# Expert results added to the output by indirect transfers, lists by one-hot matmuls, units in two interleaved walks

## What was changed

The lists are made on chip: for each of 8 batches of 8 x 128 choices VectorE writes one-hot rows (is the choice's place in this column, in this row of the list), and TensorE multiplies them, so that the sums in PSUM are the list of tokens and the list of weights. This comes before the first shared unit. The shared units' results are stored to the output at once; a routed unit's rows are multiplied with their weights as ScalarE evicts them, and are added to the output rows in DRAM by an indirect transfer that accumulates. A unit's add waits until the unit before it has landed. Padding rows go to 256 extra rows of the output. The units are no longer taken in the order of the experts: units of even and of odd number walk through one half of the list each, and where a unit has the expert of the unit two before, the row numbers of partitions 16 to 127 are set out of bounds, so that their weights aren't fetched again.

```diff
+KEPT = 16
...
-        yg = sb("y_of_tile", [P, YW, TOPK, D])
+        HT = NT // 2
+        HOTS = TOPK * NT // HT
+        hot = sb("place_hot", [P, 2, HT, P])
+        hot_row = sb("row_hot", [P, 2, HT, 2, LR])
...
 # SyncE
-                sp.wait_ge(scattered, 16 * NT * TOPK)
-                sp.dma_start(list_i[:, :], listed.rearrange("(r p) o -> r (p o)", p=P)).then_inc(list_loaded, 16)
+                for t in range(NT):
+                    sp.wait_ge(added, t + 1)
+                    sp.dma_start(out_rows[t], acc[:, t, :]).then_inc(out_stored, 16)
                 for par in range(2):
                     sp.wait_ge(y_stored[par], 16 * UR * len(range(SU + par, UN, 2)))
-                for n in range(YW):
-                    collect(0, n)
...
 # GpSimd
                     pool.indirect_dma_start(buf[:, par, :], None, src,
-                                            bass.IndirectOffsetOnAxis(w_at[:, par, :], 0)).then_inc(got[par], 16)
+                                            bass.IndirectOffsetOnAxis(w_at[:, par, :], 0),
+                                            bounds_check=(NE + 1) * P - 1, oob_is_err=False).then_inc(got[par], 16)
...
-                for t in range(NT):
-                    for k in range(TOPK):
-                        pool.indirect_dma_start(listed, bass.IndirectOffsetOnAxis(placei[:, k, t:t + 1], 0),
-                                                ids[:, t, k:k + 1], None).then_inc(scattered, 16)
...
                     pool.wait_ge(y_at_set, g.u + 1).then_inc(pool_passed, 1)
+                    if g.first(SU + 1):
+                        pool.wait_ge(out_stored, 16 * NT)
+                    else:
+                        pool.wait_ge(y_stored[1 - g.par], 16 * UR * (g.turn + g.par)).then_inc(pool_passed, 1)
                     for h in range(UR):
                         pool.wait_ge(y_made, UR * g.u + (h + 1)).then_inc(pool_passed, 1)
-                        pool.indirect_dma_start(yr, bass.IndirectOffsetOnAxis(y_at[:, g.par, h:h + 1], 0),
-                                                y[:, g.par, h, :], None).then_inc(y_stored[g.par], 16)
+                        pool.indirect_dma_start(out, bass.IndirectOffsetOnAxis(y_at[:, g.par, h:h + 1], 0),
+                                                y[:, g.par, h, :], None, compute_op=ALU.add)\
+                            .then_inc(y_stored[g.par], 16)
 # ScalarE
-                        act.activation(y[:, g.par, h, :], dps[:, h, :], ACT.Copy).then_inc(y_made, 1)
+                        act.activation(y[:, g.par, h, :], dps[:, h, :], ACT.Copy,
+                                       scale=list_f[:, 2, bass.ds(UR * g.u + h, 1)]).then_inc(y_made, 1)
 # VectorE
+                def hots(q):
+                    par, k, t = q % 2, q * HT // NT, slice(q * HT % NT, q * HT % NT + HT)
+                    if q > 1:
+                        dve.wait_ge(list_up, q - 1)
...
+                    ids, ws = hot_row[:, par, :, 0, :], hot_row[:, par, :, 1, :]
+                    dve.tensor_tensor(ws, each(row_start[:, k, t], LR), across(row_starts, LR), ALU.is_equal)\
+                       .then_inc(hot_made, 1)
+                    dve.tensor_tensor(hot[:, par, :, :], each(column[:, k, t], P), across(columns, P), ALU.is_equal)\
+                       .then_inc(hot_made, 1)
+                    dve.wait_ge(hot_made, 4 * q + 1)
+                    dve.tensor_tensor(ids, ws, each(token_no[:, t], LR), ALU.mult).then_inc(hot_made, 1)
+                    dve.wait_ge(hot_made, 4 * q + 3)
+                    dve.tensor_tensor(ws, ws, each(wk[:, k, t], LR), ALU.mult).then_inc(hot_made, 1)
+                def lists():    # seven short operations on [128, 94]
...
+                    step(lambda: dve.tensor_tensor(kept[:, :], unit_e[:, 2:RU], unit_e[:, 0:RU - 2], ALU.is_equal))
+                    step(lambda: dve.scalar_tensor_tensor(out=w_rows[:, 2:RU], in0=kept[:, :], scalar=beyond,
+                                                          in1=w_rows[:, 2:RU], op0=ALU.mult, op1=ALU.add))
...
                 places()
+                for q in range(HOTS):
+                    hots(q)
+                lists()
...
                 slots(dve, slot)
-                dve.wait_ge(added, UR * SU)
-                for n in range(YW):
-                    total(0, n, first=True)
-                with dve.Fori(1, NT // YW) as i:
-                    for n in range(YW):
-                        total(i, n)
 # TensorE
                 pe.wait_ge(rt, 4)
+                for q in range(HOTS):
+                    pe.wait_ge(hot_made, 4 * q + 4)
+                    for t in range(HT):
+                        last = pe.matmul(xps[:, 0, 0:2 * LR], hot[:, q % 2, t, :],
+                                         hot_row[:, q % 2, t, :, :],
+                                         start=(q == 0 and t == 0), stop=(q == HOTS - 1 and t == HT - 1))
+                    last.then_inc(list_up, 1)
+                pe.wait_ge(list_made, 4)
                 turn(Unit(0, 0))
 # routing_constants
+    unused = B * S + 1 + column + P * (np.arange(LR, dtype=np.float32) % UR)[None, :]
+    order = np.arange(RU) // 2 + np.arange(RU) % 2 * ((RU + 1) // 2)
+    beyond = np.where(column < KEPT, 0, (NE + 1) * P).astype(np.float32)
```

More of the change, by code:

```diff
@@ L1460, in _, with moe_phase @@
                 logits(B - 1)
-def moe_phase(nc, a, acc, ident, cw, mask, xn, listed, yr, out):
+def moe_phase(nc, a, acc, ident, cw, mask, xn, out):
     W1 = 2 * KC * I
@@ L1475, in moe_phase @@
     UN = SU + RU
-    YW = 4
-    PLACED = 19
+    HT = NT // 2
+    HOTS = TOPK * NT // HT
     with ExitStack() as ctx:
@@ L1496, in moe_phase @@
         y = sb("y_rows", [P, 2, UR, D])
-        yg = sb("y_of_tile", [P, YW, TOPK, D])
-        consts = sb("routing_consts", [P, P + NE * NT + SU + RU + 1])
-        at = np.cumsum([0, P, NE * NT, SU, RU, 1])
-        before, same, starts, unit_no, expert_row = (consts[:, at[n]:at[n + 1]] for n in range(5))
+        hot = sb("place_hot", [P, 2, HT, P])
+        hot_row = sb("row_hot", [P, 2, HT, 2, LR])
+        parts = [P, NE * NT, SU, RU, 1, P, LR, LR, NT, 1]
+        consts = sb("routing_consts", [P, sum(parts)])
+        at = np.cumsum([0] + parts)
+        before, same, starts, unit_no, expert_row, columns, row_starts, unused, token_no, beyond = (
+            consts[:, at[n]:at[n + 1]] for n in range(len(parts)))
         ones = sb("ones", [P, P])
-        ids = sb("choice_ids", [P, NT, TOPK], I32)
-        unused = sb("unused_places", [LR, P], I32)
         tot = sb("tile_counts", [P, NE, NT])
@@ L1516, in moe_phase @@
         placei = sb("places_int", [P, TOPK, NT], I32)
+        column_i = sb("place_columns_int", [P, TOPK, NT], I32)
+        column = sb("place_columns", [P, TOPK, NT])
+        row_start = sb("place_row_starts", [P, TOPK, NT])
         wk = sb("place_weights", [P, TOPK, NT])
@@ L1520, in moe_phase @@
         w_rows = sb("weight_rows", [P, RU])
[L1521 to L1524, removed]
+        kept = sb("weights_kept", [P, RU - 2])
+        list_i = sb("list_int", [P, LR], I32)
+        token_i = sb("list_tokens_int", [P, LR], I32)
+        list_f = sb("list", [P, 3, LR])
         w_at = sb("w_at", [P, 2, 1], I32)
@@ L1533, in moe_phase @@
         const_loaded = sem("const_loaded")
-        ids_loaded = sem("ids_loaded")
         const_set = sem("const_set")
         pool_passed = sem("pool_passed")
-        emptied = sem("list_emptied")
-        unused_loaded = sem("unused_loaded")
         ranks_up = sem("ranks_up")
         rt = sem("routing_step")
-        scattered = sem("scattered")
-        list_loaded = sem("list_loaded")
+        hot_made = sem("hot_made")
         list_made = sem("list_made")
@@ L1568, in moe_phase @@
         y_stored = [sem("y_stored_even"), sem("y_stored_odd")]
-        y_got = [sem(f"y_got_{r}") for r in range(YW)]
-        summed = sem("summed")
         out_stored = sem("out_stored")
@@ L1587, in __init__ @@
                 self.split = 2 * i + (c - (SU - 2) if self.routed else c)
-                self.lists = self.known and c == SU - 2
             def __add__(self, k):
@@ L1609, in slots @@
                 slot(Unit(0, c))
-        yd = yr[0:TOPK * B * S, :].rearrange("(k t p) d -> t p k d", k=TOPK, p=P)
         xd = xn.rearrange("(u h p) d -> u p h d", p=P, h=UR)
-        out_rows = out.rearrange("(t p) d -> t p d", p=P)
+        out_rows = out[0:B * S, :].rearrange("(t p) d -> t p d", p=P)
         w1_rows = a["moe_w1"].rearrange("e p c -> (e p) c")
@@ L1625, in _ @@
                 sp.dma_start(consts[:, :], a["routing"]).then_inc(const_loaded, 16)
-                sp.dma_start(unused[:, :], a["unused_places"]).then_inc(unused_loaded, 16)
                 x_shared(0)
@@ L1629, in _ @@
                 sp.dma_start(raw1[:, 0, :], a["moe_w1"][0]).then_inc(s1_got[0], 16)
-                sp.dma_start(ids[:, :, :], a["choice_ids"]).then_inc(ids_loaded, 16)
```

(96 more changed lines are left out.)

## The program it belongs to

```python
x = x + ffn(layernorm(x))

scores = sigmoid(x @ gate_w.T)                      # 2048 tokens x 16 experts
_, topk_idx = top_k(scores + expert_bias, 4)        # 4 experts for each token
topk_w = take(scores, topk_idx); topk_w /= sum(topk_w)
combine[t, topk_idx[t]] = topk_w[t]
routed = sum over experts e of combine[:, e] * (silu(x @ wg[e].T) * (x @ wu[e].T)) @ wd[e].T
return routed + shared_swiglu(x)                    # I = 256 hidden columns
```

## The kernel as it stood

| what | before |
|---|---|
| median of 3 runs | 1587.25 us (1584.68 to 1593.07) |
| profiled execution's own time | 1574.42 us |
| its span | 1572.6 us |
| mean granted TensorE clock | 0.918 |
| PE, DVE, ACT, POOL busy | 1331.6, 964.6, 636.2, 728.1 us |
| scatter of result rows, 94 indirect transfers of 256 KB, median from issue to landing | 5.1 us |
| gather of weight rows, 94 indirect transfers, median from issue to landing | 6.9 us |

### One profiled run, no edit

The page is one execution under the profiler, slowest core; times in us unless marked ns, Lnnn a source line. Parts: engine busy times, 40 slices in busy tenths (PEclk is TensorE's granted clock), DMA queues, the critical chain, the costliest instruction groups (busy, mean ns, idle before and its releaser), DMA issues. The chain is left out here.

```text
span 1572.6 us, 22983 instructions
## 1 busy us (share of the span) xinstructions
PE 1331.6 (85%) x8114; PEld 1152.6 (73%) x8114; DVE 964.6 (61%) x1432; ACT 636.2 (40%) x990; POOL 728.1 (46%) x590
## 2 busy tenths in 40 slices
PE   5999999996599999999993347979999999999920
PEld 4888888886478778788882237869888899989920
DVE  5454544442257488889888773356566666666657
ACT  4222222112355346554541122236566666656610
POOL 1323333320445354444431037647677777777610
PEclk9999999998699999999995558979999999999965
DMA  5000000000223233233321055266777777777778
GB/s 217 15 14 13 13 13 13 0 0 1 65 91 107 94 113 125 89 130 108 125 76 40 14 150 41 20 215 228 262 268 269 261 272 267 267 267 267 254 275 298
DMA packets 64184, 210.80 MB, mean 134 GB/s; under 512 B 10038, under 2 KB 10610, under 8 KB 57220
## 3 DMA queue, kind: packets, MB, share of 16 engines
q0 software_dynamic: 30656, 123.31, 22.7%
q1 hardware_dynamic: 33476, 86.80, 17.5%
HBM read 176.97 MB, written 33.11 MB: 134 GB/s over the span
## 5 line engine op out<-in xcount | busy, mean ns | idle before, releaser
L1986 PE MATMUL m_g_ps<-m_xT_halves_sb,m_w_halves_sb 128*128 128x256 f32 x2640 | 336.2, 287 | 10.1 <-issue 9.3
L1986 PEld LDWEIGHTS m_g_ps<-m_xT_halves_sb,m_w_halves_sb 128*128 128x128 f32 x2640 | 325.6, 194 | 11.8 <-issue 11.7
L1366 PE MATMUL k_g_ps<-cols_halves,k_w_halves_sb 128*128 128x512 f32 x768 | 184.7, 397 | 5.3 <-DVE k_hidden_halves_sb L1253 3.9
L1378 PE MATMUL k_d_ps<-k_w_halves_sb,k_hidden_halves_sb 128*128 128x512 f32 x768 | 185.7, 395 | 0.0
L1366 PEld LDWEIGHTS k_g_ps<-cols_halves,k_w_halves_sb 128*128 128x128 f32 x768 | 145.7, 191 | 37.0 <-issue 5.0
L1378 PEld LDWEIGHTS k_d_ps<-k_w_halves_sb,k_hidden_halves_sb 128*128 128x128 f32 x768 | 142.9, 189 | 31.4 <-issue 2.9
L2002 PE MATMUL m_d_ps<-m_w_halves_sb,m_hidden_halves_sb 128*128 128x512 f32 x660 | 164.0, 398 | 0.0
L1782 DVE TENSOR_TENSOR m_w_halves_sb<-m_w_raw_sb,m_w_halves_sb 128x2048 fp32r<-128x2048 f32 x49 | 112.4, 2293 | 80.5 <-ACT m_w_halves_sb L1715 80.5
L1666 POOL DMA_INDIRECT m_w_raw_sb<-moe_w,m_w_at_sb x94 | 138.9, 1477 | 31.4 <-issue 30.5
L530 PE MATMUL proj_ps<-attn_w_halves_sb,hT_halves_sb 128*128 128x512 f32 x576 | 143.9, 404 | 1.6 <-DVE hT_halves_sb L370 1.6
L1700 POOL DMA_INDIRECT expert_rows<-m_y_rows_sb,m_y_at_sb x94 | 111.2, 1183 | 64.3 <-ACT m_y_rows_sb L1751 44.1
(11 more groups left out here) (223 smaller groups left out, 2237.9 us busy)
## 6 DMA issues: line engine op xcount, KB each, us to landing
k_w_raw_sb<-ffn_w SPq DMA_DIRECT2D x64, 512.0 KB, 3.4
m_y_of_tile_sb<-expert_rows SPq DMA_DIRECT2D x16, 1024.0 KB, 7.6
xin_sb<-x SPq DMA_DIRECT2D x8, 512.0 KB, 3.4
k_x_sb<-x SPq DMA_DIRECT2D x8, 512.0 KB, 4.2
k_vT_sb<-ctx SPq DMA_DIRECT2D x8, 512.0 KB, 3.6
xn_rows<-k_xn_rows_of_batch_sb SPq DMA_DIRECT2D x8, 512.0 KB, 3.0
m_x_rows_sb<-xn_rows SPq DMA_DIRECT2D x8, 512.0 KB, 8.1
out<-acc SPq DMA_DIRECT2D x16, 256.0 KB, 7.0
```

The lines of the kernel that those rows point to most:

```text
L1366: last = pe.matmul(gps[:, c, :], w1(par, x, k, c), cols[:, y, k, bass.ds(j * TB, TB)], start=(m == 0 and k == 0), stop=(m == 2 and k == KC ...
L1378: last = pe.matmul(dps[:, t, :], hh[:, par, x, c, t * P:(t + 1) * P], w2(par, y, c), start=(e == 0 and m == 0 and c == 0), stop=(e == FS - ...
L1986: last = pe.matmul(gps[:, g.par, part, c, :], w1h[:, g.par, i, w:w + P], xh[:, g.par, j, k, :], start=(m == 0 and k == 0), stop=(m == 2 an ...
```

## Forecast, written ahead of the run

The prediction took TensorE to bound the routed walk. Savings of 62 us at the end, 13 us of wait and 15 us by clock, less 42 us for lists, gave about 48 us: 1539 us, between 1512 and 1588 us.

## On the chip

Slower: a run takes 0.67% more time than it did.

The changed kernel is slower by two thirds of a per cent: 1595.97 us median of 20 runs (1590.13 to 1605.19) against 1586.4 us of 20 runs of the kernel before; the ratio is 1.0067, 95% interval 1.0049 to 1.0086. The profiled execution of after took 1599.12 us, its span is 1597.3 us.

A forecast was written before the change was run, and what follows sets the result against it.

The forecast's parts named there:

- the end would lose about 62 us: After the routed walk, 1500 to 1573 us: reading back and summing rows mostly falls away, about 62 us less.
- about 10 us for what remains at the end: After the last unit: an eviction and one last add stay, some 10 us by the 5.1 us landing of the old scatter.
- making the lists would cost 42 us: Ahead of the first shared unit, fully on the path: eight batches on VectorE and short operations add about 42 us.
- the old wait: Around 1000 to 1040 us: TensorE's wait for the list, busy only 27 us, goes, about 13 us less.
- a higher clock: In the shared units: a higher clock may give back some 15 us of the cost of making the lists.
- fewer weight rows would hardly shorten a unit: Routed walk: fetching fewer weight rows takes load from the DMA engines, share 0.72, but hardly shortens a unit.
- TensorE sets the pace: Routed walk, 1400 to 1500 us: TensorE is busy 99.62 of 100 us and its instructions per unit stay as they are.
- this way to the other side: Routed walk: nearly full GpSimd lengthens each of 47 units by 1.5 to 2 us, near 1610 us; slower 0.14.
- a landing later than the 8.3 us between the stores of two units: Routed walk: an accumulating transfer landing later than 8.3 us would lengthen every unit by 1.5 to 2 us.

## Review

### Why the prediction was wrong

The main cause of the measured outcome is that GpSimd, which writes the descriptors of all indirect transfers, became the engine that paces the routed walk, that is the 47 routed units one after another: an adding transfer of 128 rows of 2 KB takes it 1.6 us where a plain one takes 1.0 us, two a unit. A routed unit went from 9.78 to 11.06 us, +59.3 us over 46 units, and that is more than the 52.2 us that the new end of the kernel gives. With the adding stores turned back into plain ones, which leaves out the sum over a token's experts, and nothing else changed, the kernel took 1542.38 us in place of 1595.97 us. With adding stores put into the kernel before, and a fill of their destination long ahead of them, it took 1645.98 us in place of 1585.27 us.

The prediction was 1539 us, and its points stand so:

- That the end would lose about 62 us was right in kind: the end shrank by 52.2 us. It took 28.0 us from the last unit's first layer on, since the last units' adds wait for one another's landing, about 5 us each; with a second destination for the odd units and no such wait it took 23.2 us. The forecast left about 10 us for what remains at the end.
- That making the lists would cost 42 us, less 13 us for the old wait and 15 us for a higher clock, was right: this stretch became 7.7 us longer, against 14 us forecast, with 39.6 us more ahead of the shared units and 31.9 us less in them. The granted clock from 1000 to 1040 us went from 0.82 to 1.00, the upper of its two levels (2.4 GHz), after TensorE had worked on the one-hot matmuls, and a shared unit took 9.4 us.
- That fewer weight rows would hardly shorten a unit was right, though not for the reason given, that TensorE sets the pace: with all rows fetched the changed kernel took 1597.32 us, where GpSimd sets the pace and spends as long on a row that is left out.
- The step that failed is that TensorE sets the pace of the walk and the change leaves its instructions as they are, so that a unit stays as long as it was. The sum held no term for GpSimd's descriptors. They took it 9.3 of the 9.78 us of a unit before, so 0.5 us was all the room there was, and 11.0 of 11.06 us after. Of the 1.7 us that they grew by, 1.1 us is in the two stores (2 x (1.773 - 1.207)) and 0.6 us in the gathers of tokens and weights together.
- The prediction did name this way to the other side, with 1.5 us a unit and 1610 us, and gave it little weight, a chance of 0.14 for slower. The size was near (1.3 us a unit). Its other reason, a landing later than the 8.3 us between the stores of two units, did not come: the adding stores landed after 5.3 us. What it lacked was a price: the trace held no adding transfer, and a new form of instruction on an engine with 5% of room was taken as free until shown otherwise.

A second part of GpSimd's 11 us was in the kernel before too and was not in the prediction: about 2 us a unit in which its descriptor writing stands still while VectorE runs a 2.29 us subtraction with both inputs in SBUF, or its 1.23 us sister. A gather that takes 0.98 us alone took 2.88 us beside it and ended 0.90 us after it. The Trainium skill's page "SBUF — State Buffer", in the section "SBUF: two separate sides", says that VectorE and GpSimd share a pair of ports under an exclusive lock, that an operation of VectorE with two SBUF inputs contends for it with a GpSimd operation that reads SBUF, and that whichever starts first holds the other up. The trace agrees as far as it goes: this row started after the subtraction and ended only after it, and rows already under way when such a subtraction began took 0.98 to 1.58 us, as they do alone; that the ports are the reason no run shows. Cut to an eighth of its columns, which leaves out most of the low half of a unit's first-layer weights, the subtraction let the gathers fall to 1.03 us, and the kernel with the adding stores still in it took 1536.18 us. The kernel before had a stall of nearly the same size, some 1.7 us a unit (7.5 us of rows, of which six unstretched ones of 0.94 to 0.99 us make 5.8), and TensorE still set its pace; no run made this cut in the kernel before. Of the 0.6 us that the gathers grew by, about 0.2 us are rows that nothing stretched (0.98 to 1.01 us in place of 0.94 to 0.99); that the rest is more of this stall is argued from where the stretched rows end, and no run separates it.

So the change trades 52 us of end for work on an engine that had half a microsecond of room a unit. GpSimd has to carry both, the dearer descriptors and the stall, to be slower than TensorE by so much: making the stores plain gave back 54 us, and cutting the subtraction 60 us.

### What to carry to other kernels

Where one engine is nearly full and another is beside it at 95%, add up the second one's rows for one unit, gaps included, before a cost is put on it: 9.3 of 9.78 us is not idle time. An indirect transfer that adds is dearer for the engine that issues it, and for the DMA engines too (share 0.71 from 1200 to 1300 us, 0.55 with plain stores in the same kernel), but here only the first sets the pace; so ask what it costs in descriptors, and whether fewer and larger transfers, or a later sum, cost less. The rows that an indirect gather leaves out save bytes and no descriptors, which helps only where the DMA engines are the limit.

The Trainium skill's page "DMA: Bandwidth & Descriptors", in the section "SWDGE vs HWDGE vs iDMA", says that a transfer that accumulates can be issued from GpSimd alone; no run here tried another engine.

### What the runs showed of the hardware

- An adding indirect transfer of 128 rows of 2 KB took GpSimd 1.55 to 1.62 us where nothing stretched it, a plain one 0.96 to 1.04 us, and the adding one made 64 packets more; in the busy walk the adding one landed 5.3 us after its issue and the plain one of the kernel before 5.1 us, at the quiet end 5.0 and 2.72 us.
- With 112 of 128 rows out of bounds in the gathers of 31 of 47 units, a gather took GpSimd as long as with none (1.178 and 1.183 us on average) and the count of packets stayed, while the median landing fell from 6.7 to 4.6 us.
- GpSimd's descriptor rows that start while VectorE subtracts two SBUF inputs of 2048 columns stretch to as much as 3.1 us and end about 0.9 us after it (0.86 to 0.91 us in all 32 cases of the changed kernel from 1120 to 1480 us); a row already under way when the subtraction begins is not stretched.
